# Elementwise steps moved from ScalarE to VectorE, and one Ln for two denominators

## The diff under test

In both stages of the linear attention the first pass of elu + 1, relu(-x) on ScalarE, becomes min(x, 0) on VectorE, so that the order is VectorE, ScalarE (Exp), VectorE. The copies of V and of the context out of PSUM go from ScalarE to VectorE. In the attention's tail VectorE first copies the two denominator rows to rows 64 and 96 of an SBUF tile that is set to 1 at the start (`dpak`, the old `tln`); then it copies the numerators as before. ScalarE waits for all four copies, takes one Ln over 33 rows into the emptied `py0`, and two Exp from there.

```diff
@@ -110,7 +110,7 @@
         self.V.memset(self.ones_r16[:, :], 1.0)
         self.V.memset(self.ones512[:, :], 1.0)
         self.V.memset(self.ones_c16[:, :], 1.0)
-        self.V.memset(self.tln[:, :], 0.0)
+        self.V.memset(self.tln[:, :], 1.0)
         self.sv.inc(self.V.memset(self.ones_rf[:, :], 1.0))
         self.V.drain()
 
@@ -315,7 +315,7 @@
                             self.wt(16)
                             e_k = st.inc(T.matmul(ppk[half][:, :], self.ones_r16[:, 0:128],
                                                   wka_b[:, hs], start=False, stop=True))
-                            self.w(T, ss, v_free[half])
+                            self.w(T, sv, v_free[half])
                             for kt in range(NT):
                                 self.wt(8 + kt)
                                 T.matmul(ppv[half][:, :], self.xnt[kt][:, sl], wva[kt][:, hs],
@@ -323,27 +323,26 @@
                             self.wt(17)
                             e_v = st.inc(T.matmul(ppv[half][:, :], self.ones_r16[:, 0:128],
                                                   wva_b[:, hs], start=False, stop=True))
-                            self.w(Sc, st, e_k)
-                            self.w(Sc, sv, te_free[ei])
-                            Sc.activation(tm[ei][:, :], ppk[half][:, :], AF.Relu, scale=-1.0)
-                            Sc.drain()
-                            tm_free[ei] = ss.inc(Sc.activation(tm[ei][:, :], tm[ei][:, :],
-                                                               AF.Exp, scale=-1.0))
+                            self.w(V, st, e_k)
                             self.w(V, ss, tm_free[ei])
                             self.w(V, st, kbuf_cons)
+                            self.w(V, sv, te_free[ei])
                             V.drain()
+                            e_m = sv.inc(V.tensor_single_scalar(tm[ei][:, :], ppk[half][:, :],
+                                                                0.0, ALU.min))
+                            self.w(Sc, sv, e_m)
+                            tm_free[ei] = ss.inc(Sc.activation(tm[ei][:, :], tm[ei][:, :], AF.Exp))
+                            self.w(V, ss, tm_free[ei])
                             k_free[half] = sv.inc(V.scalar_tensor_tensor(
                                 kbuf[tt][:, hs], ppk[half][:, :], 0.0, tm[ei][:, :],
                                 op0=ALU.max, op1=ALU.add))
                             te_free[ei] = k_free[half]
                             ei ^= 1
-                            self.w(Sc, st, e_v)
-                            self.w(Sc, st, kbuf_cons)
-                            v_free[half] = ss.inc(Sc.activation(vbuf[tt][:, hs],
-                                                                ppv[half][:, :], AF.Copy))
+                            self.w(V, st, e_v)
+                            self.w(V, st, kbuf_cons)
+                            v_free[half] = sv.inc(V.tensor_copy(vbuf[tt][:, hs], ppv[half][:, :]))
                     e_tiles = sv.n
                     self.w(T, sv, e_tiles)
-                    self.w(T, ss, ss.n)
                     for dt in range(NT):
                         for eh in range(2):
                             b = (dt * 2 + eh) % 2
@@ -421,7 +420,6 @@
                 ei = 0
                 qfree = [0, 0]
                 cfree = [0, 0]
-                te_free1 = [0, 0]
                 ep_evt = [0] * NT
                 for ch in range(8):
                     c0 = ch * 512
@@ -439,18 +437,16 @@
                         e_q = st.inc(T.matmul(
                             ppa[b][:, :], wqa_b[:, ot * 128:ot * 128 + 128],
                             self.ones512[:, :], start=False, stop=True))
-                        self.w(Sc, st, e_q)
-                        self.w(Sc, sv, te_free1[ei])
-                        Sc.activation(tm[ei][:, :], ppa[b][:, :], AF.Relu, scale=-1.0)
-                        Sc.drain()
-                        e_e = ss.inc(Sc.activation(tm[ei][:, :], tm[ei][:, :],
-                                                   AF.Exp, scale=-1.0))
+                        self.w(V, st, e_q)
+                        V.drain()
+                        e_m = sv.inc(V.tensor_single_scalar(tm[ei][:, :], ppa[b][:, :],
+                                                            0.0, ALU.min))
+                        self.w(Sc, sv, e_m)
+                        e_e = ss.inc(Sc.activation(tm[ei][:, :], tm[ei][:, :], AF.Exp))
                         self.w(V, ss, e_e)
-                        V.drain()
                         qfree[b] = sv.inc(
                             V.scalar_tensor_tensor(qch[ot][:, :], ppa[b][:, :], 0.0,
                                                    tm[ei][:, :], op0=ALU.max, op1=ALU.add))
-                        te_free1[ei] = qfree[b]
                         ei ^= 1
                     e_qdone = sv.n
                     self.w(T, sv, e_qdone)
@@ -466,15 +462,15 @@
                     e_z = sv.inc(V.tensor_copy(r_z16[:, :], r_z[:, :]))
                     for et in range(NT):
                         b = et % 2
-                        self.w(T, ss, cfree[b])
+                        self.w(T, sv, cfree[b])
                         for dt in range(NT):
                             ins = T.matmul(ppb[b][:, :], KV16[dt][:, et * 128:et * 128 + 128],
                                            qch[dt][:, :], start=(dt == 0), stop=(dt == NT - 1))
                         e_c = st.inc(ins)
-                        self.w(Sc, st, e_c)
-                        cfree[b] = ss.inc(Sc.activation(cch[et][:, :], ppb[b][:, :], AF.Copy))
-                    e_cdone = ss.n
-                    self.w(T, ss, e_cdone)
+                        self.w(V, st, e_c)
+                        cfree[b] = sv.inc(V.tensor_copy(cch[et][:, :], ppb[b][:, :]))
+                    e_cdone = sv.n
+                    self.w(T, sv, e_cdone)
                     self.w(T, sv, e_z)
                     e_zb = st.inc(T.matmul(pzb[:, :], self.ones_rf[:, :], r_rz[:, :],
                                            start=True, stop=True))
@@ -717,6 +713,7 @@
                 expb = [E(nc.sbuf_tensor(f"expb{i}", [128, 1024], BF16)) for i in range(2)]
                 ybuf = [E(nc.sbuf_tensor(f"ybuf{i}", [64, 512], BF16)) for i in range(2)]
                 r_d01 = [E(nc.sbuf_tensor(f"r_d01_{i}", [1, 1024], BF16)) for i in range(2)]
+                dpak = self.tln
                 kpair = E(nc.sbuf_tensor("kpair", [128, S], BF16))
                 trim = E(nc.sbuf_tensor("trim", [128, 128], BF16))
                 psc = [E(nc.psum_tensor(f"psc{i}", [128, 1024], F32)) for i in range(2)]
@@ -733,6 +730,7 @@
                 py_evac = [0, 0]
                 py_recip = [0, 0]
                 mask_done = [0, 0]
+                dpak_free = [0]
                 rd_i = [0]
                 nc_i = [0]
                 pend_y = None
@@ -786,22 +784,24 @@
                         py0, py1 = pys[pyset]
                         rb = rd_i[0]
                         rd_i[0] ^= 1
-                        self.w(Sc, st, e_ylast)
-                        self.w(Sc, self.sh[rb], self.sh[rb].n)
-                        Sc.activation(self.r_rstd[:, :], py0[64:65, :], AF.Ln)
-                        Sc.activation(self.r_var[:, :], py1[64:65, :], AF.Ln)
-                        Sc.drain()
-                        Sc.activation(r_d01[rb][:, 0:512], self.r_rstd[:, :], AF.Exp,
-                                      scale=-1.0)
-                        py_recip[pyset] = ss.inc(
-                            Sc.activation(r_d01[rb][:, 512:1024], self.r_var[:, :],
-                                          AF.Exp, scale=-1.0))
                         self.w(V, st, e_ylast)
+                        self.w(V, ss, dpak_free[0])
                         self.w(V, self.sh[0], self.sh[0].n)
                         self.w(V, self.sh[1], self.sh[1].n)
                         V.drain()
+                        V.tensor_copy(dpak[64:65, :], py0[64:65, :])
+                        e_dp = sv.inc(V.tensor_copy(dpak[96:97, :], py1[64:65, :]))
                         V.tensor_copy(ybuf[0][:, :], py0[0:64, :])
                         py_evac[pyset] = sv.inc(V.tensor_copy(ybuf[1][:, :], py1[0:64, :]))
+                        self.w(Sc, sv, py_evac[pyset])
+                        self.w(Sc, self.sh[rb], self.sh[rb].n)
+                        Sc.activation(py0[0:33, :], dpak[64:97, :], AF.Ln)
+                        Sc.drain()
+                        Sc.activation(r_d01[rb][:, 0:512], py0[0:1, :], AF.Exp,
+                                      scale=-1.0)
+                        dpak_free[0] = py_recip[pyset] = ss.inc(
+                            Sc.activation(r_d01[rb][:, 512:1024], py0[32:33, :],
+                                          AF.Exp, scale=-1.0))
                         self.w(Q, sv, py_evac[pyset])
                         self.w(Q, ss, py_recip[pyset])
```

## What the kernel has to compute

```python
# linear attention, x is the layernorm
Q = elu(x @ Wq.T + bq) + 1.0      # = max(q, 0) + exp(min(q, 0))
K = elu(x @ Wk.T + bk) + 1.0
V = x @ Wv.T + bv
KV = einsum('bnd,bne->bde', K, V)
Z = einsum('bnd,bd->bn', Q, K.sum(axis=1) + 1e-06)
context = einsum('bnd,bde->bne', Q, KV) / Z[..., None]
out = context @ Wo.T + bo
...
# causal attention, 16 heads of 64; q, k rotated, k and v from low-rank factors
scores = einsum('bhqd,bhkd->bhqk', q, k) / sqrt(64)
attn = softmax(where(mask, scores, min), axis=-1)
y = einsum('bhqk,bhkd->bhqd', attn, v)
out = y @ Wproj
```

## The kernel as it stood

| what | us |
|---|---|
| median of 2 executions | 6747.48 (6490.54 to 7004.42) |
| the profiled execution, its own time | 6480.88 |
| its span on the slowest core | 6479.6 |
| TensorE matmul busy | 4786.8 (74%) |
| ScalarE busy | 1979.6 (31%) |
| VectorE busy | 1371.6 (21%) |
| mean granted TensorE clock, slowest core | 0.835 of full speed |

### Its profile

How to read it: one execution, slowest core, us unless ns; L and a number is a source line. 1 busy time by engine, 2 the same in 40 slices (tenths; PEclk the granted TensorE clock), 3 DMA queues, 4 the chain that set the end, 5 groups by cost and what they waited for, 6 DMA issues and landing times.

```text
span 6479.6 us, 56569 instructions; the slowest of 8 cores (6430.6 to 6479.6 us)
## 1 busy us (share of the span) xinstructions
PE 4786.8 (74%) x19408; PEld 1766.8 (27%) x19408; DVE 1371.6 (21%) x2222; ACT 1979.6 (31%) x2670; POOL 81.7 (1%) x158
## 2 busy tenths in 40 slices
PE   3599677749987887576687687686785555997887
PEld 0133222214433333221222222122221112443333
DVE  4322343420001222223202202202102440000000
ACT  1222122213330000004575575675672002331000
POOL 0000000000010000000000000000000000001000
PEclk6799788869998888796787787887887777998898
DMA  3200211132235223200000000000002224226333
GB/s 91 39 1 1 65 50 42 44 80 77 75 96 133 87 98 104 51 1 5 4 6 5 4 7 5 4 6 5 5 6 85 86 91 103 75 75 157 111 104 117
DMA packets 259270, 356.27 MB, mean 55 GB/s; under 512 B 20341, under 2 KB 168053, under 8 KB 256694
## 3 DMA queue, kind: packets, MB, share of 16 engines
q1 hardware_dynamic: 237462, 304.53, 14.3%
q0 software_dynamic: 21536, 48.12, 4.4%
HBM read 257.96 MB, written 142.74 MB: 62 GB/s over the span
## 4 chain that ended last, share of the span: by engine, by line
PE 62%; DVE 12%; ACT 11%; DMA 7%; issue 4%; DVEq 2%; ACTq 1%; POOL 1%; SPq 0%; POOLq 0%
PE f2pyo L584 7%; ACT expb L862 7%; PE f1pyo L584 6%; PE f1pph L537 6%; PE f2pph L537 6%; PE py L826 4%; PE psc L843 4%; PE py L830 3%; DVE xnt L235 2%; PE pr L947 2%; PE ppt L489 2%; PE ppv L321 2%; PE ppk L313 2%; PE ppb L471 2%; PE p L683 2%
## 5 line engine op out<-in xcount | busy, mean ns | idle before, releaser
L862 ACT ACTIVATE expb<-psc 128x1024 bf16<-128x1024 f32 x896 | 894.1, 1024 | 184.9 <-PE psc L850 171.9
L826 PE MATMUL py<-expb,vpair 128*65 128x512 bf16 (+3 forms) x1152 | 472.2, 410 | 295.8 <-ACT expb L862 272.9
L584 PE MATMUL f2pyo<-f2hb,f2w 128*128 128x512 bf16 x2048 | 462.5, 390 | 130.4 <-DMA f2hb<-scr_h 112.0
L584 PE MATMUL f1pyo<-f1hb,f1w 128*128 128x512 bf16 x2048 | 474.4, 396 | 50.2 <-DVE xnt L235 23.7
L537 PE MATMUL f1pph<-xnt,f1w 128*128 128x512 bf16 x2048 | 449.9, 381 | 64.4 <-DMA f1w<-w 60.1
L537 PE MATMUL f2pph<-xnt,f2w 128*128 128x512 bf16 x2048 | 448.5, 380 | 61.8 <-DMA f2w<-w 56.0
L843 PE MATMUL psc<-xnt,kpair 64*128 64x512 bf16 (+3 forms) x1152 | 473.7, 411 | 7.4 <-DVE vpair L780 7.3
L850 PE MATMUL psc<-xnt,kpair 64*128 64x512 bf16 (+3 forms) x1152 | 474.1, 412 | 0.0
L830 PE MATMUL py<-expb,vpair 128*65 128x512 bf16 (+3 forms) x1152 | 472.8, 410 | 0.0
L865 ACT ACTIVATE expb<-psc 128x512 bf16<-128x512 f32 (+3 forms) x256 | 112.2, 438 | 845.5 <-PE psc L855 841.0
L803 DVE CAST ybuf<-py 64x512 bf16<-64x512 f32 x64 | 43.7, 683 | 1501.3 <-PE py L830 1440.6
(11 more groups left out here) (198 smaller groups left out, 4840.6 us busy)
## 6 DMA issues: line engine op xcount, KB each, us to landing
p_xf<-xT SPq DMA_DIRECT2D x16, 2048.0 KB, 8.8
scr_h<-f1hs SPq DMA_DIRECT2D x256, 128.0 KB
f1hb<-scr_h SPq DMA_DIRECT2D x64, 512.0 KB, 9.0
scr_h<-f2hs SPq DMA_DIRECT2D x256, 128.0 KB
f2hb<-scr_h SPq DMA_DIRECT2D x64, 512.0 KB, 9.0
scr<-p_x1f SPq DMA_DIRECT2D x8, 2048.0 KB, 6.9
f1xf<-scr SPq DMA_DIRECT2D x8, 2048.0 KB, 14.0
scr<-f1x2f SPq DMA_DIRECT2D x8, 2048.0 KB, 8.0
```

Source lines behind the costliest of these rows:

```text
L584: ins = T.matmul(pyo[ot][:, :], w2s[jt][:, ot * 128:ot * 128 + 128], hb[gi][:, jj * 512:jj * 512 + 512], start=(jt == 0), stop=(jt == NJ - 1))
L826: T.matmul(py0[0:65, pcol0:512], vpair[:, pt * 130:pt * 130 + 65], expb[pbank][:, pcol0:512], start=(pt == 0), stop=(pt == plast))
L862: exp_free[bank] = ss.inc(Sc.activation(expb[bank][:, :], psc[bank][:, :], AF.Exp, scale=0.125))
```

## On the chip

The changed kernel takes 6839.25 us in the median (6641.33 to 7007.24, 11 executions), the kernel before 6488.17 us (6483.82 to 7004.42, 10 executions). At 6488 us the interval is 152 to 179 us of loss (0.0235 and 0.0276 times 6488).

The account below looks back on a forecast made before the run. In the causal attention, ScalarE's exponentials and TensorE's products alternate, each waiting for the other. Terms of 87, 10 and 9 us sum to 106 us on 6490.54, about 6600; a little for the clock gives 6610 us, range 6530 to 6740.

Parts of the forecast that it names:

- the tail: Causal attention, end of each query chunk: next exponential about 1.55 us later at 56 of 64 tails, TensorE waiting; 87 us.
- the pair ends: Attention: the eight other tails hold up the next pair's key copies by two added copies, 1.2 us each; 10 us.
- the query stage: Linear attention: minimum queues on VectorE behind the previous chunk's layernorm, exponential follows; 1.3 us at seven boundaries, 9 us.
- the key and value stage: Linear attention: VectorE has slack there, so nothing was counted.
- The clock: TensorE's clock may fall in the longer gaps; "a little" added on top of about 6600 us.
- The strongest way to the other side: Work queued on TensorE behind the tails hides the stall; shorter ScalarE work shows, near 6460 us; no separate chance given.

## Review

### Why the prediction was right or wrong

**The main cause.** The change made the kernel 2.56% slower (interval 2.35% to 2.76%), mostly because of the tail of the causal attention. ScalarE runs in program order; its reciprocals of the denominators now stand behind four VectorE copies, and so does the next exponential, for which TensorE is already idle. With the new tail alone the kernel took 6621.47 us, 136 us more than before, and TensorE's waits for the exponentials grew from 272.9 to 388.1 us. With nothing changed but that ScalarE waits for the two numerator copies, it took 6548.13 us, 62 us more, though no operation had been added. With the whole change, but the Ln behind two copies in place of four, it took 6579.97 us, 62 us less than the whole change. The last two times are of one execution each; TensorE's waits in their traces, 55 us longer than before and 79 us shorter than with the new tail alone, say the same.

**Right: the place, the direction and the way.** I said that the tail would lose more by waiting than it gained by one Ln less, and that TensorE would pay for it at the 56 tails that are followed by exponentials. The profile shows the saved Ln: ScalarE's work in a tail is 1.87 us (from the start of the Ln at 4331.60 us to the next exponential at 4333.47 us) where it was 2.32 us (4284.99 to 4287.31 us). It shows the wait too, 2.38 us of idle ScalarE in front of that Ln. And exactly 56 of TensorE's waits for the exponentials are longer than 1.2 us, before and after.

**Wrong in size: the tail.** This is the step that failed most. I gave 1.55 us a tail, 87 us in all, for the later start of the next exponential. With the new tail alone the 56 waits grew from 112.9 to 224.9 us, by 112 us or 2.00 us a tail; in a pair of tails, one of each trace, the gap grew by 1.88 us (2.24 to 4.12 us). Two terms were too small. I took the spacing of the two numerator copies, 0.60 us, for all four, but the two copies of single rows come 0.70 us apart, so that the four take 2.70 us (4328.75 to 4331.45 us) and not the 2.45 us that I had counted (3978.55 to 3981.0 us). And I let ScalarE start as VectorE ended; it starts 0.15 us later (4331.60 us). The working had a slip of its own as well: the next exponential moved from 3981.42 to 3982.9 us is 1.48 us later, not 1.55. With the two corrections, 0.25 and 0.15 us, the 1.48 us become the 1.88 us of that pair. Why some other tails wait up to 4.51 us was not looked into.

**Right by luck: the pair ends.** I gave 10 us, for eight ends of head pairs at 1.2 us each. The key products' waits there grew by about 11 us with the new tail alone (from 83.6 to 94.4 us), but they are seven, as the last pair has none behind it, and each grew by about 1.5 us.

**Wrong: a term left out in the query stage.** I gave this stage 9 us, for the minimum that queues behind the layernorm. That wait grew by about 10 us, close to the forecast (34.0 to 44.0 us with the whole change; 35.7 to 45.8 us on one and the same core with the old tail put back). But with the old tail put back the stage grew by about 25 us, and the kernel took 6518.18 us, 34 us more than before. I had counted nothing for the context copies on VectorE: they stand behind a reciprocal of one row that takes 3.34 us, and TensorE waits 11.5 us for them over eight chunks. With these copies back on ScalarE that wait was gone, and the lowest time was 6504.77 us where it had been 6518.18 us.

VectorE also takes longer over the moved steps than ScalarE did, as four groups show (busy us, mean ns), first of the kernel before, then of the changed kernel:

```profile
L444 ACT ACTIVATE tm<-ppa 128x512 f32<-128x512 f32 x64 | 38.3, 598 | 229.4 <-PE ppa L439 213.6 <-DVE qch L451 15.8
L475 ACT ACTIVATE cch<-ppb 128x512 bf16<-128x512 f32 x64 | 38.3, 598 | 109.4 <-PE ppb L471 109.4
...
L442 DVE TENSOR_SCALAR tm<-ppa 128x512 f32<-128x512 f32 x64 | 44.3, 692 | 57.5 <-PE ppa L437 54.9
L471 DVE CAST cch<-ppb 128x512 bf16<-128x512 f32 x64 | 43.3, 686 | 59.6 <-PE ppb L467 59.6
```

The Trainium skill, on the page "ScalarE: Activation LUTs" (section Rules for kernel authors), advises VectorE and not ScalarE for relu, max and min, and names a speed in bf16 as the reason. This trace does not agree for float32 sources in PSUM: relu took ScalarE 598 ns and the minimum takes VectorE 692 ns on the same 128x512 tile, and the context copy went from 598 to 686 ns. The page "VectorE: DVE Perf Modes" of the Trainium skill (section Why PSUM operands drop a tier) says that an operation with a float32 operand in PSUM gets none of VectorE's faster modes. The trace agrees as far as it goes: the minimum takes the same 692 ns as a two-input operation of that size (L495).

**Right: the key and value stage.** I counted nothing there, and it stayed within 2 us (451.1 us before, 453.0 us with the old tail put back, both on core 4).

**The clock: a small part.** I added "a little" for TensorE's clock in the longer gaps. In one tail of the trace with the new tail alone, the granted clock is 1.00 ahead of the gap (4348.0 to 4352.4 us) and 0.50 behind it (4356.9 to 4358.9 us), the lower of its two levels, 1.2 GHz in place of 2.4; a matmul that took 0.38 us takes 0.61 us. But the kernel before falls to it at its tails as well: the first value product behind the wait is slow there in 39 of the 56 tails, and in all 56 with the new tail. Over the attention stage, of the kernel before and of the new tail alone:

```profile
2976.00:4901.00 1925.00, 1435.46 (x5680) 410.71 (x5680) 349.87 (x721) 1230.47 (x1660) 0.00 (x0) 0.79 0.02 5
...
2979.00:5032.00 2053.00, 1442.41 (x5678) 411.81 (x5678) 436.56 (x847) 1201.64 (x1597) 0.00 (x0) 0.78 0.02 5
```

TensorE was busy 1435.46 us at a granted clock of 0.79 before and 1442.41 us at 0.78 with the new tail alone: 7 us of about 130.

The Trainium skill's page "TensorE: Matmul & The Clock Gate" (section HAM oscillation — how this bites in real kernels) tells of a kernel whose bursts of matmuls are parted by long waits, and says that each burst begins at the low clock. The trace agrees for the new tail, with the low clock at the first product in all 56 tails, but the price here is those 7 us.

**The sum.** I had 106 us and 6610 us as the likeliest time, just inside 2%, with the range 6530 to 6740 us. The executions that are compared lie at 6641 to 6681 us, inside the range, but the median of all, 6839.25 us, lies outside it; the loss of 152 to 179 us is about one and a half times my sum. In place of my 87, 10 and 9 us the runs show 112 us at the tails, 11 at the pair ends and about 25 in the query stage, 148 in all; the 7 us of longer matmuls come on top. The strongest way to the other side, work queued on TensorE that would hide the stall, did not occur: each added microsecond of delay before the exponential came back as about one in TensorE's wait.

### What to carry to other kernels

Before moving an operation to a less busy engine, look at what stands ahead of it in that engine's program, and at what now has to wait for it: VectorE was busy 21% of the span, and still the copies waited behind a reciprocal, and the exponentials behind the copies. Where an engine alternates with TensorE, a wait in its program delays all that follows in it, not only the operation that needs the data: here the moved wait alone cost 62 us. If work must be handed over at such a place, let the receiver wait for the least that it needs; here that took back more than half of what the tail had lost (75 of 129 us in the attention).

### What was not expected of the hardware

A VectorE copy of one row of 512 float32 values out of PSUM takes 0.69 us, as long as one of 64 rows (0.68 us), and two of them in a row come 0.70 us apart where the two 64-row copies come 0.61 us apart. The cause of the wider spacing was not tried. The reciprocal of one row of 512 values takes 3.34 us, about five such copies. An Ln over 33 rows takes 0.59 us on ScalarE, as long as the Ln over one row that it replaced.
